# Attention values one step later, one shared group norm per step, and q spread ahead of its DRAM round trip

## The chip, the cores and the metric

The kernel runs on one core of a Trainium2 chip. The metric is device time in microseconds, the median of 3 runs; lower is better.

## The reference

Four residual layers on 16 images of 16x16 pixels and 128 channels, each behind a group norm `_gn` of 32 groups (4 channels and all pixels of an image):

```python
x = x + _L0_conv_ref(_gn(x), L0_conv_w_qkv, L0_conv_w_out, L0_conv_b_out)    # linear attention, 8 heads of 16
x = x + _L1_conv_ref(_gn(x), L1_conv_qkv_w, L1_conv_qkv_b, L1_conv_bias_table)
x = x + _L2_conv_ref(_gn(x), L2_conv_kernel, L2_conv_bias)    # 3x3 convolution, 8 groups, bias, relu
x = x + _L3_conv_ref(_gn(x), L3_conv_W)                       # 3x3 convolution, 32 groups

# the core of _L1_conv_ref: 4 windows of 8x8 pixels, 16 heads of 8
qkv = (part @ qkv_w.T + qkv_b).reshape(n * NW, WS, 3, N_HEAD, HEAD_DIM)
q, k, v = (qkv[:, :, 0] * SCALE, qkv[:, :, 1], qkv[:, :, 2])
attn = jnp.einsum('wihd,wjhd->whij', q, k)
attn = attn.reshape(n, NW, N_HEAD, WS, WS) + bias[None, None] + MASK[None, :, None]
attn = jax.nn.softmax(attn, axis=-1).reshape(n * NW, N_HEAD, WS, WS)
out = jnp.einsum('whij,wjhd->wihd', attn, v).reshape(n * NW, WS, c)
```

## The kernel before

Channels lie on the partitions, and an image is 256 columns. The work is a software pipeline of 22 steps over 16 images with seven stages (GN0, LIN, WQK, WSM, WPV, CV2, CV3): in a full step every stage works on another image, and each engine has one fixed order of work, tied to the others by semaphores. The window attention computes the scores twice (`guard_scores` for the row maxima, then `scores` with the maximum as an added row), exponentiates them on ScalarE, and multiplies them by the values in fp16 high and low parts. The low part of the probabilities, p - p_hi, is taken on GpSimd and, for a quarter, on VectorE. q and k go through DRAM to be stacked by head quadrant; q is spread over its heads behind that, half on VectorE and half on ScalarE. Each of the four group norms has its own moment matmul on TensorE, its own small operations on VectorE, and its own power on GpSimd.

Of the kernel before, what the change touches and what calls it, by code (L numbers as in the profile page):

```python
# [26 lines left out]
ALU = mybir.AluOpType  # L27
# [8 lines left out]
TAP = 3  # L36
# [10 lines left out]
VW = HD + 1  # L47
# [8 lines left out]
LOW_CUT = HEADS * WS // 2  # L56
GN_ON_ACT = (0, 2)
STEPS = IMAGES + CV3
UNROLL = 3
FIRST_FULL = CV3 + 1  # L60

CONSTS = [("ident", C), ("group_avg", C), ("group_sum", C), ("head_block", C), ("head_of_quad", QH),
          ("mirror", WS), ("twice_ident", WS), ("mask", NW * WS)]
# [10 lines left out]
def build(nc, x, w_qkv0, wq0_t, w_out0, b_out0, w_qkv1_t, b_qkv1, table, w2, b2, w3, consts, out,  # L74
          qk_dram, pad2_dram, pad3_dram):
    cols, n_const = const_columns()
    with ExitStack() as ctx:
# [6 lines left out]
        def sem(name):  # L84
# [12 lines left out]
        conv2_b = sb("conv2_b", [C, 1])  # L97
# [7 lines left out]
        minus_half = sb("minus_half", [C, 1])  # L105
# [5 lines left out]
        neg_var = sb("neg_var", [C, 4])  # L111
# [17 lines left out]
        qk_split = sb("qk_split", [C, 4, PIX], F16)  # L129
        q_stack = sb("q_stack", [STACK, QUADS, PIX], F16)  # L130
        k_stack = sb("k_stack", [C, QUADS, PIX], F16)

        q_spread = sb("q_spread", [C, QUADS, NW, QH, WS], F16)
        v_rows = sb("v_rows", [2 * WS, 2, HEADS, HD])

        v_hi = sb("v_hi", [2 * WS, 2, 2, HEADS, VW], F16)
        v_lo = sb("v_lo", [2 * WS, 2, 2, HEADS, VW], F16)
# [5 lines left out]
        p_rsum = sb("p_rsum", [2 * WS, 2, PAIRS, 2])  # L143
# [4 lines left out]
        relu2 = sb("relu2", [C, PIX])  # L148
# [16 lines left out]
        s_qk = sem("qk_stored")  # L165
# [11 lines left out]
        STACKS_SET = 5  # L177
        TABLES_SET = 3
        BIAS_STEPS = 3
        names = ("kv0 kmax kexp ket ktok ctxp ctxs krs mp ms gp gs yp x1 "  # L180
                 "qkp qkhi qklo qspd qspa v1p vr vhi vlo sa0 sa1 max0 max1 maxtp maxt "
                 "sb0 sb1 exp0 exp1 plo0 plo1 plo1b pv0 pv1 rs0 rs1 at0 at1 op x2 "
                 "c2p relu x3 c3p outs").split()
        ev = {n: sem("ev_" + n) for n in names}
        gn_ev = [{n: sem(f"gn{i}_{n}") for n in ("bn6", "mv", "mom", "gp", "gm", "nv", "ve", "rstd", "xn")}
                 for i in range(4)]
# [14 lines left out]
        def image(n):  # L201
            return x_all[:, bass.ds(n * PIX, PIX)] if not isinstance(n, int) else x_all[:, n * PIX:(n + 1) * PIX]
# [8 lines left out]
        gn_bank = [bank6, bank5, bank6, bank7]  # L211
        gn_psum = [gn_bank[i][:, PIX + 2 * i:PIX + 2 * i + 2] for i in range(4)]
        s_b = [bank01, bank23]
        pv_psum = [bank01[:, 0:PAIRS * 2 * 2 * VW], bank23[:, 0:PAIRS * 2 * 2 * VW]]
        pv_view = [p.rearrange("p (h w c) -> p h w c", h=PAIRS, w=2) for p in pv_psum]
        v1_psum = bank23[:, 512:512 + 2 * C]
# [5 lines left out]
        q_psum, k_psum = bank6[:, 0:PIX], bank6[:, PIX:2 * PIX]  # L222
        c3_psum, c2_psum, out_psum = bank7[:, 0:PIX], bank7[:, 0:PIX], bank7[:, 0:PIX]

        class Step:


            def __init__(self, t, counts=None):
                self.t, self.counts, self.register = t, counts, counts is not None

            def on(self, stage):
                return self.register or 0 <= self.t - stage < IMAGES

            def before(self, stage):

                return self.register or 0 < self.t - stage < IMAGES + 1 or self.t - stage > IMAGES

            def first(self, stage):

                return not self.register and self.t == stage  # L240
# [4 lines left out]
            def this(self, stage):  # L245

                return self.counts[stage] if self.register else self.t - stage + 1

            def last(self, stage):

                return self.counts[stage + 1] if self.register else min(self.t - stage, IMAGES)

        def low_part(eng, wx, cut):

            return eng.tensor_tensor(p_lo[:, wx, cut], p[:, wx, cut], p_hi[:, wx, cut], ALU.subtract)  # L255
# [18 lines left out]

        def ready(eng):


            eng.wait_ge(s_setup_dve, 1)
# [5 lines left out]
        def _(sp):  # L284
# [16 lines left out]
            for dst, src in [(win_w[:], w_qkv1_t), (win_b[:], b_qkv1), (conv2_w[:], w2), (conv2_b[:], b2),  # L301
                             (conv3_w[:], w3)]:
                sp.dma_start(dst, src).then_inc(s_w, 16)
# [4 lines left out]

            by_quadrant = qk_dram.rearrange("(g p) part n -> part p g n", g=QUADS)
# [8 lines left out]
            def load_copies(stack, parts, loaded):  # L318

                for c, part in enumerate(parts):  # L320
                    sp.dma_start(stack[QC * c:QC * (c + 1)], by_quadrant[part]).then_inc(loaded, 16)

            def step(st):
                n = st.image(CV3)
                dst = out[:, bass.ds(sp.snap(sp.to_reg(n * PIX)), PIX)] if st.register else out[:, n * PIX:(n + 1) * PIX]
                if st.on(WSM):
                    ready(sp)
                    sp.wait_ge(ev["maxt"], st.this(WSM))
                    row = q_spread[STACK:STACK + 1].rearrange("p g w r i -> p (g w r i)")
                    sp.dma_start(row.rearrange("p (a c) -> p a c", a=MAXIMA), max_t[:]).then_inc(s_maxrow, 16)  # L330
                if st.on(WQK):
                    ready(sp)
                    sp.wait_ge(ev["qklo"], st.this(WQK))
                    if st.before(WQK):
                        sp.wait_ge(s_q_stack, 16 * COPIES * st.last(WQK))
                        sp.wait_ge(s_k_stack, 16 * COPIES * st.last(WQK))
                    sp.dma_start(qk_dram, qk_split[:]).then_inc(s_qk, 16)
                    sp.wait_ge(s_qk, 16 * st.this(WQK))
                    if st.before(WQK):
                        sp.wait_ge(ev["qspd"], st.last(WQK))  # L340
                        sp.wait_ge(ev["qspa"], st.last(WQK))
                    load_copies(q_stack, (0, 0, 1), s_q_stack)
                if st.on(WPV):
                    ready(sp)
                    sp.wait_ge(gn_ev[2]["xn"], st.this(WPV))
                    if st.on(CV2):
                        sp.wait_ge(s_stack[2], 16 * TAP * st.this(CV2))
                    sp.dma_start(pad2_dram, xn2[:].rearrange("p y x -> p (y x)")).then_inc(s_pad[2], 16)
                if st.on(WQK):
                    if st.on(WSM):  # L350
                        sp.wait_ge(ev["sb1"], st.this(WSM))
                    load_copies(k_stack, (2, 3, 2), s_k_stack)
                if st.on(WPV):
                    sp.wait_ge(s_pad[2], 16 * st.this(WPV))
                    if st.on(CV2):
                        sp.wait_ge(ev["c2p"], st.this(CV2))
                    load_shifts(2, stack2, pad2_dram)
                if st.on(CV2):
                    ready(sp)
                    sp.wait_ge(gn_ev[3]["xn"], st.this(CV2))  # L360
                    if st.on(CV3):
                        sp.wait_ge(s_stack[3], 16 * TAP * st.this(CV3))
                    sp.dma_start(pad3_dram, xn3[:].rearrange("p y x -> p (y x)")).then_inc(s_pad[3], 16)
                    sp.wait_ge(s_pad[3], 16 * st.this(CV2))
                    if st.on(CV3):
                        sp.wait_ge(ev["c3p"], st.this(CV3))
                    load_shifts(3, stack3, pad3_dram)
                if st.on(CV3):
                    ready(sp)
                    sp.wait_ge(ev["outs"], st.this(CV3))  # L370
                    sp.dma_start(dst, out_sb[:]).then_inc(s_out, 16)

            over_steps(sp, step)
            sp.wait_ge(s_out, 16 * IMAGES)
            sp.wait_ge(s_qk, 16 * IMAGES)
# [5 lines left out]
        def _(pe):  # L381
# [11 lines left out]
            def scores(wx):  # L393

                for b in range(2):
# [4 lines left out]
                    for g in (2 * b, 2 * b + 1):  # L400
                        for half in range(2):
                            part = slice(WS * half, WS * half + WS)
                            w = 2 * wx + half
                            mm = pe.matmul(s_b[wx][part, PIX * g:PIX * g + PIX], k_stack[:, g, window(w)],  # L404
                                           q_spread[:, g, w].rearrange("p r i -> p (r i)"),
# [3 lines left out]
            def guard_scores(c, dst):  # L409

                for g in (2 * c, 2 * c + 1):
                    for w in range(NW):
                        for r in range(2):
                            at = ((g % 2) * 8 + w * 2 + r) * WS
                            h = QH * g + 2 * r
                            pe.matmul(dst[:, at:at + WS],  # L416
                                      q_spread[0:STACK, g, w, 2 * r:2 * r + 2, :].rearrange("p r i -> p (r i)"),
                                      k_stack[0:STACK, g, window(w)], start=True, stop=False)
                            mm = pe.matmul(dst[:, at:at + WS], bias[:, w, h * WS:(h + 2) * WS],  # L419
# [3 lines left out]
            def values(wx):  # L423

                for hp in range(PAIRS):
                    dst = pv_view[wx][:, hp]
                    sl = slice(2 * WS * hp, 2 * WS * (hp + 1))
                    vh, vl = (t[:, wx, :, 2 * hp:2 * hp + 2, :].rearrange("p w h c -> p w (h c)") for t in (v_hi, v_lo))
# [5 lines left out]
            def group_moments(i):  # L434
                return pe.matmul(gn_psum[i], c_("group_sum" if i in GN_ON_ACT else "group_avg"), moments[:, i, :], start=True, stop=True)  # L435

            def step(st):
                if st.on(WSM):
                    if st.first(WSM):
# [6 lines left out]
                    if st.before(WSM):  # L446
                        pe.wait_ge(ev["at0"], st.last(WSM))
# [559 lines left out]
```

## Time and profile before

| | before |
|---|---|
| median of 3 runs | 405.36 us (403.58 to 405.64) |
| the profiled execution's own time | 405.73 us |
| its span, instructions | 403.9 us, 10034 |
| TensorE busy (matmul) | 300.0 us, 74% |
| VectorE busy | 282.9 us, 70% |
| ScalarE busy | 189.4 us, 47% |
| GpSimd busy | 116.7 us, 29% |
| granted TensorE clock, mean | 0.829 |
| DMA | 38.50 MB, 33.4% of 16 engines |

Busy time is the time in which an instruction of the engine runs; the span is the profiled stretch of the program. Matmul ends are modelled, so a busy TensorE isn't one at its peak.

### The profile page before, as it was taken

Reading aid. Unit: us, or ns where it says so; the run is one execution under the profiler, and the core shown is the slowest. Engines: PE = TensorE matmul, PEld = TensorE weight load, DVE = VectorE, ACT = ScalarE, POOL = GpSimd, SP = SyncE. Lnnn points to the kernel's source line nnn. Section 1 sums busy time; section 2 is a strip of 40 time slices with the busy share of each in tenths; the row PEclk is TensorE's granted clock in tenths of the full one; section 3 lists DMA queues with packets and bytes.
Section 4 is the critical chain, followed back from the end, with each engine's and each line's share of the span. In section 5 each row is a group of like instructions: output and inputs, shape, how many; then the busy total and the mean of one; then the engine's idle time right before and its main releaser. Section 6 shows DMA issues by size and latency. Waiting matters only on the chain. (4 is left out here: it accounts for less than half of the span.)

```text
span 403.9 us, 10034 instructions
## 1 busy us (share of the span) xinstructions
PE 300.0 (74%) x3632; PEld 230.1 (57%) x3632; DVE 282.9 (70%) x723; ACT 189.4 (47%) x418; POOL 116.7 (29%) x172
## 2 busy tenths in 40 slices
PE   0755287796888888888888888888897967676362
PEld 0444266584858585857575757575767664534120
DVE  2176749787878787878787878787969686854320
ACT  2423164838382828282828282828283717250000
POOL 8062013415050505050515141414232223131100
PEclk9999996969696969696969696969696969887555
DMA  6702010223334342425252424252525252504232
GB/s 177 219 0 65 2 52 16 80 54 105 96 101 112 94 120 85 128 79 135 71 141 82 133 82 131 74 140 66 147 66 149 64 148 69 145 19 127 83 80 75
DMA packets 40848, 38.50 MB, mean 95 GB/s; under 512 B 5600, under 2 KB 38112, under 8 KB 40800
## 3 DMA queue, kind: packets, MB, share of 16 engines
q1 hardware_dynamic: 40800, 37.87, 33.4%
q8 instruction: 29, 0.48, 0.5%
q14 instruction: 19, 0.16, 0.1%
HBM read 26.12 MB, written 11.60 MB: 93 GB/s over the span
## 5 line engine op out<-in xcount | busy, mean ns | idle before, releaser
L904 POOL TENSOR_SCALAR var_eps<-neg_var 128x1 f32<-128x1 f32 x64 | 12.6, 196 | 265.5 <-DVE neg_var L612 264.2
L416 PE MATMUL bank<-k_stack,q_spread 96*128 96x64 f16 x512 | 56.2, 240 | 16.0 <-DVE attn L640 8.4
L623 DVE TENSOR_SCALAR xn<-x_all,group_mom,rstd 128x256 f32<-128x256 f32 x64 | 58.9, 921 | 13.0 <-POOL rstd L908 12.6
L389 PE MATMUL bank<-stack,conv_w 128*32 128x256 f32 x768 | 55.8, 429 | 13.4 <-DMA stack<-xn_scratch 10.4
L416 PEld LDWEIGHTS bank<-k_stack,q_spread 96*128 96x128 f16 x512 | 54.2, 129 | 17.3 <-issue 17.3
L419 PE MATMUL bank<-mirror,bias 128*128 128x64 f16 x512 | 56.6, 241 | 0.0
L419 PEld LDWEIGHTS bank<-mirror,bias 128*128 128x128 f16 x512 | 54.5, 130 | 0.0
L255 POOL TENSOR_TENSOR p_lo<-p,p_hi 128x1024 f16<-128x1024 f32 (+1 forms) x32 | 52.8, 1669 | 3.0 <-ACT p_hi L790 3.0
L389 PEld LDWEIGHTS bank<-stack,conv_w 128*32 128x32 f32 x768 | 25.8, 119 | 32.9 <-issue 12.9
L435 PE MATMUL bank<-moments,cst 128*128 128x2 f32 x128 | 24.6, 262 | 25.5 <-DVE moments L601 17.6
L881 ACT ACTIVATE k_exp<-bank,neg_kmax 128x256 f32<-128x256 f32 x16 | 7.6, 474 | 76.0 <-DVE neg_kmax L753 76.0
L651 DVE TENSOR_REDUCE neg_max<-bank 128x16 f16<-128x1024 f32 x32 | 39.0, 1218 | 5.6 <-PE bank L419 4.1
L435 PEld LDWEIGHTS bank<-moments,cst 128*128 128x128 f32 x128 | 21.1, 207 | 35.8 <-DVE moments L601 23.6
L908 POOL TENSOR_TENSOR rstd<-var_eps,minus_half 128x1 f32<-128x1 f32 x64 | 37.3, 582 | 5.6 <-POOL var_eps L904 0.4
L790 ACT ACTIVATE p<-bank 128x1024 f32<-128x1024 f32 x32 | 32.8, 1025 | 12.8 <-PE bank L404 12.8
L872 ACT ACTIVATE q_spread<-q_stack,cst 96x1024 f16<-96x1024 f16 x32 | 34.9, 1143 | 2.9 <-DMA q_stack<-qk_scratch 2.9
L790 ACT ACTIVATE p_hi<-bank 128x1024 f16<-128x1024 f32 x32 | 32.9, 1028 | 0.0
L429 PE MATMUL bank<-v_hi,p_hi 128*128 128x36 f16 x256 | 24.7, 187 | 10.6 <-DVE p_lo L255 7.4
L429 PEld LDWEIGHTS bank<-v_hi,p_hi 128*128 128x128 f16 x256 | 23.0, 107 | 13.2 <-DVE p_lo L255 9.1
L553 PE MATMUL bank<-xn,lin_w 128*128 128x256 f32 x32 | 12.8, 484 | 21.8 <-DVE xn L623 21.8
L398 PE MATMUL bank<-bias,mirror 128*64 128x512 f16 x128 | 25.5, 395 | 1.0 <-DMA q_spread<-max_t 1.0
L707 DVE TENSOR_TENSOR x_all<-relu,x_all 128x256 f32<-128x256 f32 x16 | 6.8, 425 | 26.8 <-ACT relu L855 26.8
(85 smaller groups left out, 673.4 us busy)
## 6 DMA issues: line engine op xcount, KB each, us to landing
stack<-xn_scratch SPq DMA_DIRECT2D x96, 161.0 KB, 3.0
xn_scratch<-xn SPq DMA_DIRECT2D x32, 162.0 KB, 2.8
qk_scratch<-qk_split SPq DMA_DIRECT2D x16, 256.0 KB, 2.0
q_stack<-qk_scratch SPq DMA_DIRECT2D x48, 64.0 KB, 2.0
k_stack<-qk_scratch SPq DMA_DIRECT2D x48, 64.0 KB, 2.1
x_all<-in_x SPq DMA_DIRECT2D x4, 512.0 KB, 5.8
out_ct<-out_sb SPq DMA_DIRECT2D x16, 128.0 KB, 2.9
table_raw<-in_table SPq DMA_DIRECT2D x16, 32.0 KB
```

The source lines that it names most:

```text
L255: return eng.tensor_tensor(p_lo[:, wx, cut], p[:, wx, cut], p_hi[:, wx, cut], ALU.subtract)
L389: mm = pe.matmul(dst[QC * g:QC * (g + 1)], weights[:, dy, g, :], stack[:, g, dy:dy + SIDE, 0:SIDE], start=(dy == 0), stop=(dy == TAP - 1))
L398: pe.matmul(s_b[wx][part, 512 * b:512 * b + 512], mirror16[:], bias[:, 2 * wx + half, 512 * b:512 * b + 512], start=True, stop=False)
L416: pe.matmul(dst[:, at:at + WS], q_spread[0:STACK, g, w, 2 * r:2 * r + 2, :].rearrange("p r i -> p (r i)"), k_stack[0:STACK, g, window(w)], ...
L419: mm = pe.matmul(dst[:, at:at + WS], bias[:, w, h * WS:(h + 2) * WS], mirror16[:], start=False, stop=True)
L429: pe.matmul(dst, p_hi[:, wx, sl], vh, start=True, stop=False)
L435: return pe.matmul(gn_psum[i], c_("group_sum" if i in GN_ON_ACT else "group_avg"), moments[:, i, :], start=True, stop=True)
L623: dve.tensor_scalar(xn[i], rows(src) if i >= 2 else src, group_mom[:, i, 0:1], rstd[:, i:i + 1], ALU.subtract, ALU.mult).then_inc(e["xn"], 1)
L651: dve.tensor_reduce(neg_max[:, cut], (bank01, bank23)[c][:].rearrange("p (a j) -> p a j", j=WS), AX_X, ALU.max, negate=True).then_inc(ev[f ...
L790: return act.activation(dst[:, wx, :], s_b[wx][:], ACT.Exp, scale=SCALE)
L872: i = act.activation(q_spread[0:STACK, :, :, r, :].rearrange("p g w i -> p (g w) i"), q_stack[:].rearrange("p g (w i) -> p (g w) i", w=NW) ...
L908: pool.tensor_tensor(rstd[:, i:i + 1], var_eps[:, i:i + 1], minus_half[:], ALU.pow).then_inc(e["rstd"], 1)
```

## The change

- The values' matmuls and the division move from stage WSM to stage WPV of the next step, and run there ahead of the output matmul and of the residual.
- v is kept as high and low parts with two buffers, by pairs of heads and one column of ones, straight from PSUM.
- The division works on 128 partitions: one reciprocal, one small product with a mask of the own head, one multiplication (before: eight operations on 64 partitions).
- One moment matmul, one evacuation, one square, one subtraction and one power serve the norms of all four stages, late in the step. The sums of norms 0 and 3 are taken on ScalarE (before: 0 and 2).
- VectorE spreads q over its heads ahead of the store to DRAM: the store of q goes from 128 to 512 KB an image, each of its three loads from 64 to 256 KB. k has its own scratch. Both stacks have two buffers.
- GpSimd takes the low parts alone, and behind all norm applications of the step.
- The bias of convolution 2 comes in as a weight row against a row of ones, and its relu and residual are one operation on VectorE.

```diff
@@ TensorE, one step
-                    guard_scores(0, bank01).then_inc(ev["sa0"], 1)
...
-                    guard_scores(1, bank23).then_inc(ev["sa1"], 1)
...
+                    wait(pe, ev["exp0"], st.last(WSM))
+                    guard_scores(0, buf).then_inc(ev["g0"], 1)
+                if st.on(WQK):
...
+                    pe.matmul(q_psum, win_w[:, 0:C], xn1[:], start=True, stop=True)
+                    pe.matmul(k_psum, win_w[:, C:2 * C], xn1[:], start=True, stop=True).then_inc(ev["qkp"], 1)
+                if st.on(WSM):
+                    wait(pe, ev["exp1"], st.last(WSM))
+                    guard_scores(1, buf).then_inc(ev["g1"], 1)
...
+                    pe.wait_ge(ev["max1"], st.this(WSM))
...
+                    pe.transpose(maxt_psum, neg_max[:], ident16[:]).then_inc(ev["maxtp"], 1)
...
+                if st.on(WPV):
+                    pe.wait_ge(ev["vlo"], st.this(WPV))
+                    pe.wait_ge(ev["plo0"], st.this(WPV))
...
+                    values(0, st.image(WPV) % 2)
+                    pe.wait_ge(ev["plo1"], st.this(WPV))
+                    values(1, st.image(WPV) % 2).then_inc(ev["pv"], 1)
...
+                    scores(0, buf).then_inc(ev["sb0"], 1)
...
+                    pe.matmul(y_psum, lin_all[:], xn0[:], start=True, stop=True).then_inc(ev["yp"], 1)
+                if st.on(WPV):
+                    pe.wait_ge(ev["attn"], st.this(WPV))
...
+                    scores(1, buf).then_inc(ev["sb1"], 1)
...
                     conv(c3_psum, conv3_w, stack3).then_inc(ev["c3p"], 1)
+                if st.norms():
+                    for i, stage in NORMS:
+                        if st.on(stage):
+                            pe.wait_ge(gn_ev[i]["mom"], st.this(stage))
...
+                    pe.matmul(norm_psum, c_("group_avg"), moments[:].rearrange("p s m -> p (s m)"),
+                              start=True, stop=True).then_inc(batch_ev["gp"], 1)
                 if st.on(GN0):
                     pe.wait_ge(gn_ev[0]["xn"], st.this(GN0))
...
                     pe.matmul(k0_psum, lin_w[:, C:2 * C], xn0[:], start=True, stop=True)
...
-                if st.on(WSM):
-                    pe.wait_ge(ev["vlo"], st.this(WSM))
-                    for wx in range(2):
-                        pe.wait_ge(ev[f"plo{wx}"], st.this(WSM))
...
-                        values(wx).then_inc(ev[f"pv{wx}"], 1)
@@ VectorE
+            def gn_variances(st):
+
+                e, n = batch_ev, st.t + 1
+                dve.wait_ge(e["gp"], n)
+                dve.tensor_tensor(group_mom[:].rearrange("p s m -> p (s m)"), norm_psum, c_("zero_eps"),
+                                  ALU.add).then_inc(e["gm"], 1)
+                dve.wait_ge(e["gm"], n)
+                dve.tensor_tensor(mean_sq[:], group_mom[:, :, 0], group_mom[:, :, 0], ALU.mult).then_inc(e["sq"], 1)
+                dve.wait_ge(e["sq"], n)
+                wait(dve, e["rstd"], n - 1)
+                dve.tensor_tensor(var_eps[:], group_mom[:, :, 1], mean_sq[:], ALU.subtract).then_inc(e["ve"], 1)
...
+            def normalise(st):
+
+                n = st.this(WPV)
+                dve.wait_ge(ev["pv"], n)
+                dve.reciprocal(p_rsum[:], pv_cols[:, :, 2 * HD]).then_inc(ev["rs"], 1)
+                dve.wait_ge(ev["rs"], n)
+                dve.tensor_tensor(p_scale[:], p_rsum[:].unsqueeze(2).to_broadcast([2 * WS, 4 * PAIRS, 2]),
+                                  c_("own_head").unsqueeze(1).to_broadcast([2 * WS, 4 * PAIRS, 2]),
+                                  ALU.mult).then_inc(ev["scale"], 1)
...
+                dve.tensor_tensor(attn[:].rearrange("p x w h q d -> p (x w h) q d"),
+                                  pv_cols[:, :, 0:2 * HD].rearrange("p a (q d) -> p a q d", q=2),
+                                  p_scale[:].unsqueeze(3).to_broadcast([2 * WS, 4 * PAIRS, 2, HD]),
+                                  ALU.mult).then_inc(ev["attn"], 1)
...
+                    for r in range(QH):
+                        i = dve.tensor_scalar(q_nat[:, :, :, r, :].rearrange("p c w i -> p (c w) i"),
+                                              q_split[:].rearrange("p c (w i) -> p (c w) i", w=NW),
+                                              c_("head_of_quad")[:, r:r + 1], None, ALU.mult)
@@ GpSimd, one step
+                if st.norms():
+                    pool.wait_ge(batch_ev["ve"], st.t + 1)
...
+                    pool.tensor_tensor(rstd[:], var_eps[:], minus_half[:], ALU.pow).then_inc(batch_ev["rstd"], 1)
+                if st.on(WSM):
+                    for i, stage in NORMS:
+                        if st.on(stage):
+                            pool.wait_ge(gn_ev[i]["xn"], st.this(stage))
+                    for wx in range(2):
+                        pool.wait_ge(ev[f"exp{wx}"], st.this(WSM))
+                        wait(pool, ev["pv"], st.last(WSM))
+                        pool.tensor_tensor(p_lo[:, wx, :], p[:, wx, :], p_hi[:, wx, :],
+                                           ALU.subtract).then_inc(ev[f"plo{wx}"], 1)
@@ SyncE, one step
+                    sp.dma_start(k_dram, k_split[:]).then_inc(s_k_nat, 16)
+                    sp.wait_ge(ev["spread"], st.this(WQK))
...
+                    sp.dma_start(q_dram, q_nat[:].rearrange("p c w r i -> p c (w r i)")).then_inc(s_q_nat, 16)
...
+                    load_copies(q_spread[:, buf].rearrange("p g w r i -> p g (w r i)"), q_dram, (0, 0, 1), s_q_stack)
```

## Rows read from the trace of the kernel before

**Rows 1.** Busy time by engine, 180 to 320 us: sum and instructions, clock, DMA.

```profile
core 0: us, PE busy (x) PEld busy (x) DVE busy (x) ACT busy (x) POOL busy (x), PEclk, DMA share, GB/s
180.00:320.00 140.00, 119.77 (x1549) 94.96 (x1549) 112.53 (x302) 77.38 (x176) 41.06 (x64) 0.83 0.38 107
```

**Rows 2.** TensorE by line, 180 to 320 us: busy us, mean ns | idle before, releaser.

```profile
L416 PE MATMUL bank<-k_stack,q_spread 96*128 96x64 f16 x224 | 24.6, 240 | 4.0 <-DVE attn L640 4.0
L429 PE MATMUL bank<-v_hi,p_hi 128*128 128x36 f16 x112 | 10.8, 187 | 2.7 <-DVE p_lo L255 2.7
L435 PE MATMUL bank<-moments,cst 128*128 128x2 f32 x54 | 9.7, 250 | 6.4 <-DVE moments L601 6.4
L553 PE MATMUL bank<-xn,lin_w 128*128 128x256 f32 x14 | 4.9, 431 | 7.2 <-DVE xn L623 7.2
```

**Rows 3.** Timelines of VectorE and GpSimd in one full step: start, us, operation.

```profile
199.28 1.97 DVE L623 TENSOR_SCALAR xn<-x_all,group_mom,rstd 128x256 f32<-128x256 f32 x1
...
209.29 1.22 DVE L651 TENSOR_REDUCE neg_max<-bank 128x16 f16<-128x1024 f32 x1
...
218.59 0.42 DVE L623 TENSOR_SCALAR xn<-x_all,group_mom,rstd 128x256 f32<-128x256 f32 x1 [0.46 <-POOL rstd L908]
...
198.97 3.30 POOL L255 TENSOR_TENSOR p_lo<-p,p_hi 128x1024 f16<-128x1024 f32 x2
```

More of the change, by code:

```diff
@@ L201, in image @@
         def image(n):
-            return x_all[:, bass.ds(n * PIX, PIX)] if not isinstance(n, int) else x_all[:, n * PIX:(n + 1) * PIX]
+            return x_all[:, n * PIX:(n + 1) * PIX]
         def interior(t):
@@ L245, in this, with norms, wait @@
             def this(self, stage):
-                return self.counts[stage] if self.register else self.t - stage + 1
+                return self.t - stage + 1
             def last(self, stage):
-                return self.counts[stage + 1] if self.register else min(self.t - stage, IMAGES)
-        def low_part(eng, wx, cut):
-            return eng.tensor_tensor(p_lo[:, wx, cut], p[:, wx, cut], p_hi[:, wx, cut], ALU.subtract)
+                return max(0, min(self.t - stage, IMAGES))
+            def norms(self):
+                return any(self.on(stage) for _, stage in NORMS)
+        def wait(eng, s, count):
+            if count > 0:
+                eng.wait_ge(s, count)
         def window_bias(eng, w, by, n):
@@ L338, in step @@
[L338 to L342, printed above, removed]
+                    wait(sp, s_k_stack, 16 * COPIES * st.last(WQK))
+                    sp.dma_start(k_dram, k_split[:]).then_inc(s_k_nat, 16)
+                    sp.wait_ge(ev["spread"], st.this(WQK))
+                    wait(sp, s_q_stack, 16 * COPIES * st.last(WQK))
@@ L373, in _ @@
-            over_steps(sp, step)
+            for t in range(STEPS):
+                step(Step(t))
             sp.wait_ge(s_out, 16 * IMAGES)
-            sp.wait_ge(s_qk, 16 * IMAGES)
+            sp.wait_ge(s_q_nat, 16 * IMAGES)
+            sp.wait_ge(s_k_nat, 16 * IMAGES)
             for s in s_pad.values():
@@ L391, in conv, with scores @@
                 return mm
-            def scores(wx):
+            def scores(wx, buf):
                 for b in range(2):
@@ L432, in values @@
                 return mm
-            def group_moments(i):
-                return pe.matmul(gn_psum[i], c_("group_sum" if i in GN_ON_ACT else "group_avg"), moments[:, i, :], start=True, stop=True)
             def step(st):
                 if st.on(WSM):
+                    buf = st.image(WSM) % 2
                     if st.first(WSM):
@@ new lines, in step @@
+                if st.on(WPV):
+                    pe.wait_ge(ev["attn"], st.this(WPV))
+                    if st.on(CV2):
+                        pe.wait_ge(ev["x3"], st.this(CV2))
+                    for w in range(NW):
+                        mm = pe.matmul(rows(out_psum)[:, w % 2 * WIN:(w % 2 + 1) * WIN, w // 2 * WIN:(w // 2 + 1) * WIN],
+                                       attn[:, w // 2, w % 2].rearrange("p h q d -> p (h q d)"),
+                                       c_("twice_ident"), start=True, stop=True)
+                    mm.then_inc(ev["op"], 1)
@@ L542, in step @@
-                if st.on(CV3):
-                    pe.wait_ge(s_stack[3], 16 * TAP * st.this(CV3))
-                    if st.on(CV2):
-                        pe.wait_ge(gn_ev[3]["gm"], st.this(CV2))
-                    else:
-                        pe.wait_ge(ev["outs"], st.last(CV3))
-                    conv(c3_psum, conv3_w, stack3).then_inc(ev["c3p"], 1)
+                    elif st.on(CV2):
+                        pe.wait_ge(ev["x3"], st.this(CV2))
+                    else:
+                        wait(pe, ev["outs"], st.last(CV3))
@@ L645, in row_maxima @@
             def row_maxima(st, c):
-                dve.wait_ge(ev[f"sa{c}"], st.this(WSM))
-                if c == 0 and st.before(WSM):
-                    dve.wait_ge(ev["maxtp"], st.last(WSM))
+                dve.wait_ge(ev[f"g{c}"], st.this(WSM))
+                wait(dve, ev["maxtp"], st.last(WSM))
                 cut = slice(c * MAXIMA // 2, (c + 1) * MAXIMA // 2)
-                dve.tensor_reduce(neg_max[:, cut], (bank01, bank23)[c][:].rearrange("p (a j) -> p a j", j=WS), AX_X,
+                dve.tensor_reduce(neg_max[:, cut], s_b[c][:].rearrange("p (a j) -> p a j", j=WS), AX_X,
@@ L668, in step @@
                 if st.on(WSM):
                     row_maxima(st, 0)
+                if st.on(WQK):
+                    dve.wait_ge(ev["qkhi"], st.this(WQK))
+                    for i, (psum, split) in enumerate(((q_psum, q_split), (k_psum, k_split))):
+                        r = dve.scalar_tensor_tensor(split[:, 1], psum, win_b[:, i:i + 1], split[:, 0],
+                                                     ALU.add, ALU.subtract)
+                    r.then_inc(ev["qklo"], 1)
+                if st.on(WSM):
@@ L715, in step @@
-                if st.on(WPV):
-                    gn_apply(st, 2, WPV, s_pad[2], 16 * st.last(WPV) if st.before(WPV) else None)
                 if st.on(LIN):
@@ L723, in step @@
+                if st.on(CV3):
+                    dve.wait_ge(ev["c3p"], st.this(CV3))
+                    wait(dve, s_out, 16 * st.last(CV3))
+                    dve.tensor_tensor(out_sb[:], c3_psum, image(st.image(CV3)), ALU.add).then_inc(ev["outs"], 1)
                 if st.on(GN0):
-                    gn_apply(st, 0, GN0, ev["yp"], st.this(LIN) if st.on(LIN) else None)
+                    gn_apply(st, 0, GN0, ev["yp"], st.this(LIN) if st.on(LIN) else 0)
                 if st.on(LIN):
-                    gn_stats(st, 1, LIN, ev["x1"])
+                    gn_apply(st, 1, LIN, ev["v1p"], st.this(WQK) if st.on(WQK) else 0)
@@ L727, in step @@
+                if st.on(WPV):
+                    gn_apply(st, 2, WPV, s_pad[2], 16 * st.last(WPV))
                 if st.on(CV2):
[L728 to L736 removed]
@@ L770, in step @@
                     window_bias(dve, 2, VECTOR, TABLES_SET)
-                    dve.wait_ge(s_w, 16 * 5)
+                    dve.wait_ge(s_w, 16 * 4)
                 if st.first(WQK):
+                    window_bias(dve, 3, VECTOR, TABLES_SET + BIAS_STEPS)
                     window_bias(dve, 1, VECTOR, TABLES_SET + 2 * BIAS_STEPS)
-            over_steps(dve, step)
+            for t in range(STEPS):
+                step(Step(t))
         @block.scalar
@@ L792, in gn_sums @@
-            def gn_sums(st, i, stage):
-                e = gn_ev[i]
-                if st.before(stage):
-                    act.wait_ge(e["gp"], st.last(stage))
-                act.activation(summed[:, i, 0], image(st.image(stage)), ACT.Copy, accum_out=moments[:, i, 0:1])
-                act.activation(summed[:, i, 1], image(st.image(stage)), ACT.Square,
-                               accum_out=moments[:, i, 1:2]).then_inc(e["mom"], 1)
-            def step(st):
+                wait(act, ev[f"plo{wx}"], st.last(WSM))
@@ new lines, in softmax_exp @@
+                wait(act, ev["pv"], st.last(WSM))
+                act.activation(p[:, wx, :], s_b[wx][:], ACT.Exp, scale=SCALE)
+                act.activation(p_hi[:, wx, :], s_b[wx][:], ACT.Exp, scale=SCALE).then_inc(ev[f"exp{wx}"], 1)
+            def gn_sums(st, i, stage):
+                wait(act, batch_ev["gp"], st.t)
+                act.activation(summed[:, i, 0], image(st.image(stage)), ACT.Copy, scale=1.0 / PIX,
+                               accum_out=moments[:, i, 0:1])
+                act.activation(summed[:, i, 1], image(st.image(stage)), ACT.Square, scale=PIX ** -0.5,
+                               accum_out=moments[:, i, 1:2]).then_inc(gn_ev[i]["mom"], 1)
@@ new lines, in step @@
+            def step(st):
+                if st.on(WQK):
+                    if st.first(WQK):
+                        act.wait_ge(s_w, 16 * 4)
+                    act.wait_ge(ev["qkp"], st.this(WQK))
+                    wait(act, ev["spread"], st.last(WQK))
+                    wait(act, s_k_nat, 16 * st.last(WQK))
+                    for i, (psum, split) in enumerate(((q_psum, q_split), (k_psum, k_split))):
+                        r = act.activation(split[:, 0], psum, ACT.Identity, bias=win_b[:, i:i + 1])
+                    r.then_inc(ev["qkhi"], 1)
@@ L802, in step @@
                 if st.on(LIN):
                     act.wait_ge(ev["ket"], st.this(LIN))
[L804 to L805 removed]
+                    wait(act, ev["ctxp"], st.last(LIN))
                     act.activation(k_tok[:].rearrange("p a c -> p (a c)"), ket_psum, ACT.Copy).then_inc(ev["ktok"], 1)
[L807 to L815 removed]
@@ L842, in step @@
                     act.wait_ge(ev["mp"], st.this(LIN))
-                    if st.before(LIN):
-                        act.wait_ge(ev["gp"], st.last(LIN))
+                    wait(act, ev["lp"], st.last(LIN))
                     act.activation(ctx_wo[:], m_psum, ACT.Copy, scale=k_rsum[:]).then_inc(ev["ms"], 1)
@@ L847, in step @@
                     act.wait_ge(ev["v1p"], st.this(WQK))
-                    if st.on(WSM):
-                        act.wait_ge(ev["vlo"], st.this(WSM))
-                    act.activation(v_rows[:].rearrange("p w h d -> p (w h d)"), v1_psum, ACT.Copy).then_inc(ev["vr"], 1)
+                    wait(act, ev["pv"], st.this(WQK) - 2)
+                    buf = st.image(WQK) % 2
+                    if st.image(WQK) < 2:
+                        act.wait_ge(s_bias[VECTOR], TABLES_SET)
+                    for half in range(2):
+                        part = slice(half * WS, (half + 1) * WS)
+                        r = act.activation(v_hi[part, buf, :, half, :, 0:2 * HD],
+                                           v1_psum[part].rearrange("p (w h d) -> p w h d", w=2, h=PAIRS), ACT.Copy)
@@ L851, in step @@
+                    r.then_inc(ev["vhi"], 1)
+                if st.on(LIN):
+                    act.wait_ge(ev["lp"], st.this(LIN))
+                    wait(act, ev["yp"], st.last(LIN))
+                    act.activation(lin_all[:], g_psum, ACT.Copy).then_inc(ev["ls"], 1)
                 if st.on(CV2):
-                    act.wait_ge(ev["c2p"], st.this(CV2))
-                    if st.before(CV2):
-                        act.wait_ge(ev["x3"], st.last(CV2))
-                    act.activation(relu2[:], c2_psum, ACT.Relu, bias=conv2_b[:]).then_inc(ev["relu"], 1)
+                    act.wait_ge(ev["x3"], st.this(CV2))
+                    gn_sums(st, 3, CV2)
@@ L884, in step @@
                     act.activation(v_tok[:].rearrange("p a c -> p (a c)"), v0_psum, ACT.Copy)
-            over_steps(act, step)
+            for t in range(STEPS):
+                step(Step(t))
         @block.gpsimd
@@ L928, in step @@
                 if st.first(LIN):
                     window_bias(pool, 0, GPSIMD, 0)
-            over_steps(pool, step)
+            for t in range(STEPS):
+                step(Step(t))
 def shape_constants():
@@ L976, in stacked @@
                 full[dx * QC + p:dx * QC + p + per, :, o // QC, o % QC] = w[:, dx, :, o].T
+        if bias is not None:
+            full[STACK, 0] = bias.reshape(QUADS, QC)
         return full
```

522 lines of the change are left out of this document (154 added, 368 removed).

## The prediction, made before the change was run

> Between 180 and 320 us seven full steps run (224 of the first score matmuls, 32 a step), so a step takes 20.0 us. TensorE is busy for 17.1 us of it, VectorE for 16.1, ScalarE for 11.1, GpSimd for 5.9 [rows 1, 2]. TensorE sets the pace; its order of work is fixed, so what counts is its own work and the waits between.
>
> Own work: four moment matmuls of 0.25 us become one, which saves 0.75 us a step; everything else is only reordered. Waits in a step: 0.9 us for moments, 1.0 us for the normalised input of the first qkv, 0.6 us for the attention output before the next scores, 0.4 us for the low parts [rows 2]. Moments and low parts should stop costing anything, and scores no longer wait for the division. Two waits come in. The shared norm sits right ahead of the key and value matmuls, so its whole chain (evacuation, squares, power, apply) is exposed: I estimate 1.7 us in place of 1.0. And the maxima's transpose has only the short key transposes between it and the second maximum of 1.22 us [rows 3]: about 1.0 us. The waits stay at the 2.9 us between 20.0 and 17.1, the work goes to 16.4: 19.3 us a step.
>
> VectorE gets slack: an application took 1.97 us beside 3.30 us of GpSimd's subtractions, against 0.42 us for another alone, and the change puts that subtraction behind the applications [rows 3]. This protects the forecast rather than adding to it. DMA traffic grows by 0.96 MB a step on a share of 0.38 [rows 1]; it has most of a step to land.
>
> Sixteen steps at 0.7 us give 11 us; a longer q round trip once in the fill, and both subtractions on GpSimd in the drain, give back about 1 us. So 395 us.
>
> The strongest way to the other side: the exposed norm chain and the wait for the maxima each cost 0.7 us more a step than I allow, and the time is 413 us.
>
> I predict 394.5 us, 8 in 10 between 380 and 408; faster 0.76, same 0.07, slower 0.17.

## The result and the profile after

The change made the kernel slower.

| | before | changed |
|---|---|---|
| median of 4 runs | 404.71 us (403.58 to 405.64) | 418.76 us (415.44 to 422.72) |
| ratio to before | | 1.0325, 95% interval 1.0235 to 1.0415 |
| the profiled execution's own time, its span | 405.73, 403.9 us | 421.68, 419.9 us |
| TensorE, VectorE, ScalarE, GpSimd busy | 300.0, 282.9, 189.4, 116.7 us | 286.6, 217.9, 145.6, 107.7 us |
| granted TensorE clock, mean | 0.829 | 0.819 |
| DMA moved | 38.50 MB | 54.11 MB |

The ratio is taken over fast executions, those within 1.5% of their kernel's fastest, and the profiled one of the changed kernel lies just outside. Every engine is busy for less time and the kernel takes longer, so the time went into waits. From the page of the changed kernel (busy tenths in 40 equal slices of the span, and the DMA queue):

```profile
span 419.9 us, 9202 instructions
PE   0336347868687878787878787878786968565342
DVE  2137564555555656565656565656575672531210
PEclk9998566886979997898889888988898896885565
q1 hardware_dynamic: 42960, 53.54, 47.2%
```

VectorE runs mostly at 5 to 6 tenths in the middle, the granted clock mostly at 8 to 9, and the DMA engines' share rose from 33.4% to 47.2%. The lowest slices lie at the head and at the end.

Where the 16.0 us between the two profiled spans lie can be read from one operation that every attention step has once, VectorE's copy of the transposed maxima. Its first and last start cut the span into head, 15 steps and end:

| kernel | head | 15 steps (one) | end | span |
|---|---|---|---|---|
| before | 54.6 | 298.0 (19.87) | 51.3 | 403.9 |
| changed | 63.3 | 299.4 (19.96) | 57.2 | 419.9 |

In the middle, where steps are full, six of them take 122.8 us before and 122.9 after: 20.47 and 20.49 us each. The forecast saving isn't there, and 8.7 us are lost at the head and 5.9 at the end; these, with 1.4 us over the 15 steps, make up the 16.0. First the full steps, by engine: the kernel before over six steps, then the changed kernel over six steps and over the stretch of [rows 1] (columns as there).

```profile
core 0: us, PE busy (x) PEld busy (x) DVE busy (x) ACT busy (x) POOL busy (x), PEclk, DMA share, GB/s
170.96:293.80 122.84, 105.52 (x1363) 82.95 (x1364) 98.82 (x266) 69.56 (x157) 38.51 (x60) 0.83 0.38 105
```

```profile
183.49:306.43 122.94, 98.55 (x1327) 77.52 (x1328) 74.60 (x205) 53.21 (x132) 31.33 (x18) 0.88 0.58 154
...
180.00:320.00 140.00, 111.55 (x1521) 87.28 (x1519) 85.91 (x238) 61.23 (x151) 33.71 (x21) 0.89 0.59 154
```

A step's TensorE work went from 17.59 to 16.43 us, and its waits from 2.88 to 4.07. TensorE's waits in those six steps, changed kernel (total us, times, longest):

```profile
PE bank L523 <- DVE xn L572: 13.1, 6, 2.2
PE bank L447 <- DVE neg_max L596: 10.2, 6, 1.7
PE bank L369 <- DVE x_all L651: 1.0, 6, 0.2
```

The four waits of [rows 2] are gone or merged: there are two long ones instead, 2.18 us for the normalised input of the key matmul (1.03 before) and 1.70 us for the second maxima. The first is a chain of short operations, in the timelines of TensorE, VectorE and GpSimd:

```profile
214.03 0.39 PE L517 MATMUL bank<-moments,cst 128*128 128x8 f32 x2
216.61 0.96 PE L523 MATMUL bank<-xn,lin_w 128*128 128x256 f32 x2 [2.19 <-DVE xn L572]
...
214.46 0.17 DVE L558 TENSOR_TENSOR group_mom<-bank,cst 128x8 f32<-128x8 f32 x1 [1.07 <-PE bank L517]
214.66 0.16 DVE L561 TENSOR_TENSOR mean_sq<-group_mom 128x4 f32<-128x4 f32 x1
214.86 0.16 DVE L564 TENSOR_TENSOR var_eps<-group_mom,mean_sq 128x4 f32<-128x4 f32 x1
216.14 1.38 DVE L572 TENSOR_SCALAR xn<-x_all,group_mom,rstd 128x256 f32<-128x256 f32 x4 [0.78 <-POOL rstd L787]
...
215.10 1.01 POOL L787 TENSOR_TENSOR rstd<-var_eps,minus_half 128x4 f32<-128x4 f32 x1 [14.11 <-DVE var_eps L564]
```

Four applications now take 1.38 us together, where one took 1.97 before [rows 3]: VectorE is relieved, as forecast, but it isn't what the step waits for. TensorE's clock in the same step (window, TensorE busy):

```profile
203.40:206.60 3.20, 3.20 (x56) 3.14 (x57) 2.17 (x9) 0.00 (x0) 0.00 (x0) 0.50 0.32 93
206.60:214.40 7.80, 7.63 (x90) 4.94 (x89) 4.43 (x13) 5.99 (x12) 0.00 (x0) 1.00 0.70 195
214.40:216.60 2.20, 0.02 (x1) 0.00 (x0) 1.29 (x6) 0.01 (x1) 1.01 (x1) 1.00 0.15 52
216.60:220.80 4.20, 4.19 (x41) 3.95 (x42) 1.98 (x5) 0.84 (x3) 2.96 (x2) 0.59 0.28 90
```

A granted clock of 0.50 is the lower of the two levels, 1.2 GHz. In this step it comes right behind the wait for the maxima (201.4 to 203.1 us, ahead of the first row), and again right behind the 2.2 us in which TensorE did nothing (0.59 is the mean of a window that is partly at it). "TensorE: Matmul & The Clock Gate" of the Trainium skill, section "What's actually happening", names these two levels and says that the clock follows TensorE's recent activity; these rows agree.

### The profile page after: what moved, and what is told of

Read it like the earlier page. It is cut to its first block and busy times, and to the rows that moved or that the text cites. A ratio compares the mean times of both kernels' runs of the same rounds, so it can differ in the third digit from the quotient of the medians.

```text
span 419.9 us, 9202 instructions
## 1 busy us (share of the span) xinstructions
PE 286.6 (68%) x3546; PEld 216.2 (51%) x3546; DVE 217.9 (52%) x578; ACT 145.6 (35%) x354; POOL 107.7 (26%) x66
## 2 busy tenths in 40 slices
DMA packets 43002, 54.11 MB, mean 129 GB/s; under 512 B 5712, under 2 KB 34128, under 8 KB 42960
## 3 DMA queue, kind: packets, MB, share of 16 engines
q1 hardware_dynamic: 42960, 53.54, 47.2%
## 5 line engine op out<-in xcount | busy, mean ns | idle before, releaser
L787 POOL TENSOR_TENSOR rstd<-var_eps,minus_half 128x4 f32<-128x4 f32 x21 | 21.2, 1009 | 275.1 <-DVE var_eps L564 275.0
L795 POOL TENSOR_TENSOR p_lo<-p,p_hi 128x1024 f16<-128x1024 f32 x32 | 67.4, 2127 | 24.5 <-DVE xn L572 24.5
L396 PEld LDWEIGHTS bank<-k_stack,q_spread 96*128 96x128 f16 x512 | 44.3, 114 | 9.4 <-issue 8.5
L399 PE MATMUL bank<-mirror,bias 128*128 128x64 f16 x512 | 46.0, 214 | 0.0
L399 PEld LDWEIGHTS bank<-mirror,bias 128*128 128x128 f16 x512 | 43.2, 113 | 2.9 <-issue 0.7
L572 DVE TENSOR_SCALAR xn<-x_all,group_mom,rstd 128x256 f32<-128x256 f32 x64 | 25.0, 449 | 24.2 <-POOL rstd L787 24.2
L409 PE MATMUL bank<-v_hi,p_hi 128*128 128x34 f16 x256 | 23.7, 189 | 7.1 <-POOL p_lo L795 7.1
L703 ACT ACTIVATE summed<-x_all 128x256 f32<-128x256 f32 x32 | 13.1, 410 | 42.6 <-DVE x_all L632 42.6
L384 PE MATMUL bank<-q_spread,k_stack 128*64 128x256 f16 x256 | 26.3, 288 | 0.0
L410 PE MATMUL bank<-v_lo,p_hi 128*128 128x34 f16 x256 | 23.3, 187 | 0.0
```

The costliest lines, as they stand in the source:

```text
L396: pe.matmul(s_b[c][:, at:at + WS], q_spread[0:STACK, buf, g, w, 2 * r:2 * r + 2, :].rearrange("p r i -> p (r i)"), k_stack[0:STACK, buf, g ...
L399: mm = pe.matmul(s_b[c][:, at:at + WS], bias[:, w, h * WS:(h + 2) * WS], mirror16[:], start=False, stop=True)
L409: pe.matmul(dst, p_hi[:, wx, sl], vh, start=True, stop=False)
L572: dve.tensor_scalar(xn[i], rows(src) if i >= 2 else src, group_mom[:, i, 0:1], rstd[:, i:i + 1], ALU.subtract, ALU.mult).then_inc(gn_ev[i] ...
L787: pool.tensor_tensor(rstd[:], var_eps[:], minus_half[:], ALU.pow).then_inc(batch_ev["rstd"], 1)
L795: pool.tensor_tensor(p_lo[:, wx, :], p[:, wx, :], p_hi[:, wx, :], ALU.subtract).then_inc(ev[f"plo{wx}"], 1)
```

## The experiments

Each kernel is the changed one with the edit shown. The comparisons are with the kernel before on the same chip, whose median was 403.86 us for the first four and 404.03 for the last two.

**The zeroing on GpSimd later.**

```diff
-            for t in (k_stack, q_spread, stack2, stack3):
+            for t in (k_stack, stack2, stack3):
                 pool.memset(t[STACK:], 0.0).then_inc(s_setup_pool, 1)
...
+            def rest_of_setup():
+
+                pool.wait_ge(batch_ev["rstd"], 1)
+                pool.memset(q_spread[STACK:], 0.0).then_inc(s_setup_pool, 1)
+                pool.wait_ge(s_setup_pool, 4)
+                pool.memset(k_stack[STACK:STACK + 1], 1.0).then_inc(s_setup_pool, 1)
+                pool.memset(stack2[STACK:STACK + 1], 1.0).then_inc(s_setup_pool, 1)
+                pool.wait_ge(s_setup_pool, STACKS_SET)
...
                     pool.tensor_tensor(rstd[:], var_eps[:], minus_half[:], ALU.pow).then_inc(batch_ev["rstd"], 1)
+                if st.first(GN0):
+                    rest_of_setup()
```

> The changed kernel with one thing moved: on GpSimd the zeroing of the two-buffered q stack and the two rows of ones come behind the first power of the shared norm, not ahead of it. Theory (start-up): the first normalised image comes 5.9 us later in the changed kernel than before (15.68 against 9.82 us) because GpSimd is still zeroing; the delay is carried to the end, so this kernel should take about 5.5 us less than the changed one (413 against 418.8) and its first normalised image should start near 10 us. Rival: the start is bound by VectorE's bias tables, which end at 56.2 us in any case; then nothing is gained.

420.32 us (419.94 to 421.99), ratio 1.041 (1.039 to 1.043): nothing gained. The rows say why. GpSimd and VectorE of this kernel:

```profile
8.94 1.02 POOL L792 TENSOR_TENSOR rstd<-var_eps,minus_half 128x4 f32<-128x4 f32 x1 [4.18 <-DVE var_eps L564]
10.01 6.92 POOL L781 MEMSET q_spread<- 32x8192 f16 x1
...
9.99 7.09 DVE L572 TENSOR_SCALAR xn<-x_all,group_mom,rstd 128x256 f32<-128x256 f32 x1 [1.23 <-POOL rstd L792]
```

The application (the operation that normalises the image) began at 9.99 us, as expected, but stood for 7.09 us until the zeroing beside it ended. The delay was moved, not removed. "SBUF — State Buffer" of the Trainium skill, section "Who interferes with whom", says that a VectorE operation in a two-port mode and a GpSimd operation exclude each other for the whole instruction; these two rows fit that, though VectorE's began 0.02 us ahead of the zeroing and was still the one held up.

**The next step's first half pass ahead of the key and value matmuls.**

```diff
                     guard_scores(0, buf).then_inc(ev["g0"], 1)
+                if st.t > 0 and not st.first(WSM):
+                    keys_values(Step(st.t - 1))
...
-                if st.on(GN0):
-                    pe.wait_ge(gn_ev[0]["xn"], st.this(GN0))
...
-                    pe.matmul(k0_psum, lin_w[:, C:2 * C], xn0[:], start=True, stop=True)
```

> The changed kernel with one thing moved on TensorE: the first half of the next step's first score pass is issued ahead of this step's key and value matmuls of layer 0, so that 1.7 us of work lies in the 2.2 us for which TensorE waited for the first normalised input. Theory (exposed norm chain): the step shortens by 1.3 to 1.7 us, from 20.5 to about 19.0, and the kernel takes 394 to 399 us. Rival (TensorE is not what the steps wait for, but DMA with 3 MB a step, or the granted clock, or GpSimd): the wait moves elsewhere and the time stays within 2 us of 418.8.

409.09 us (408.14 to 411.25), ratio 1.014 (1.011 to 1.017). Three steps of 57.48 us: 19.16 each (19.26 over ten), TensorE's waits 3.45. TensorE's waits over these three:

```profile
PE bank L462 <- DVE neg_max L602: 5.1, 3, 2.0
PE bank L396 <- issue: 4.7, 3, 1.7
PE bank L369 <- DVE x_all L657: 0.5, 3, 0.2
```

The wait for the normalised input is gone, and 1.6 us of another stands ahead of the half pass. "issue" names no releaser; by the times it is most likely the load of q: its three transfers were issued from 263.14 us on, they land in 4.5 us (median), and the pass began at 269.02. A step got 1.33 us shorter and not 1.3 to 1.7 us of waits lighter: the waits fell by 0.6 us, the busy time by 0.7, at a granted clock of 0.91. The whole kernel came to 409 us and not to 394 to 399. So the wait was a real cost, and the rival is partly right: another stands close behind it.

**Both halves of the first pass adjacent again.**

```diff
@@ TensorE
+                if st.on(WSM):
+                    wait(pe, ev["exp1"], st.last(WSM))
+                    guard_scores(1, buf).then_inc(ev["g1"], 1)
                 if st.on(WQK):
...
                     pe.matmul(k_psum, win_w[:, C:2 * C], xn1[:], start=True, stop=True).then_inc(ev["qkp"], 1)
-                if st.on(WSM):
-                    wait(pe, ev["exp1"], st.last(WSM))
-                    guard_scores(1, buf).then_inc(ev["g1"], 1)
@@ VectorE
+                if st.on(WSM):
+                    row_maxima(st, 1)
...
+                    dve.tensor_copy(max_t[:], maxt_psum).then_inc(ev["maxt"], 1)
                 if st.on(WQK):
                     dve.wait_ge(ev["qkhi"], st.this(WQK))
...
-                if st.on(WSM):
-                    row_maxima(st, 1)
...
-                    dve.tensor_copy(max_t[:], maxt_psum).then_inc(ev["maxt"], 1)
```

> The changed kernel with TensorE's order of the kernel before restored in one place: both halves of the first score pass, then the q and k matmuls (VectorE takes both maxima and then the low parts of q and k). Theory (exposed maxima): the 1.7 us for which the transpose of the maxima waited for the second maximum fall to under 0.5, the step shortens by 1.2 to 1.6 us, and the kernel takes 396 to 401 us. Rival: the low parts of q and k come later, the value matmuls of the projection wait for them instead, and less than 0.5 us a step is gained (over 411 us).

394.53 us (392.44 to 396.52), ratio 0.976 (0.972 to 0.980): 24 us below the changed kernel. The edit moves two things together, TensorE's second half pass and VectorE's second maximum, and no run separates them. Six full steps of this kernel, then its waits in them, then the clock in one step:

```profile
174.14:287.29 113.15, 90.42 (x1327) 70.38 (x1327) 73.48 (x204) 52.65 (x134) 31.31 (x18) 0.95 0.65 171
```

```profile
PE bank L523 <- DVE xn L572: 13.1, 6, 2.2
PE bank L447 <- ACT k_tok L721: 6.5, 6, 1.1
PE bank L378 <- DMA q_spread<-max_t: 1.2, 3, 0.5
```

```profile
211.50:221.40 9.90, 9.72 (x144) 7.00 (x144) 7.20 (x23) 6.41 (x15) 0.00 (x0) 1.00 0.70 181
221.40:223.60 2.20, 0.02 (x1) 0.03 (x1) 1.32 (x6) 0.00 (x0) 1.01 (x1) 1.00 0.28 83
223.60:229.20 5.60, 4.52 (x78) 4.02 (x78) 3.67 (x6) 2.31 (x9) 4.21 (x2) 1.00 0.31 94
```

A step takes 18.86 us, 1.63 less. A gain of about this size was foreseen, its make-up wasn't. The wait ahead of the transpose fell only from 1.70 to 1.08 us (now for ScalarE's copy of the transposed keys), all waits together from 4.07 to 3.79. The other 1.36 us are TensorE's busy time, 16.43 to 15.07 us for the same instructions: the clock was granted at 0.95 in place of 0.88. In the step shown it stays at 2.4 GHz through the same 2.2 us of idleness, and the step takes 17.7 us; in the next, behind the same idleness, it falls, and that one takes 20.0. The stretch behind the last copy of the maxima is 54.3 us in place of 57.2, so this edit gives back 2.9 us of the end as well.

**Both moves together.** The edits of the last two runs in one kernel.

> Both moves of TensorE's order together (first half of the next first pass ahead of the key and value matmuls; both halves adjacent ahead of q and k). If the two waits are the whole of what the steady step lost, the savings add: about 3 us a step, 17.5 us a step, 373 to 380 us. If another limit stands close behind (GpSimd's two subtractions of 4.2 us before the values, the DMA of the maxima, the clock), the two together give clearly less than the sum, 382 us or more.

399.37 us (395.55 to 404.18), ratio 0.985 (0.980 to 0.991): the savings don't add, and it isn't faster than with the adjacent halves alone. Four steps of 74.12 us make 18.53 each; "issue" ahead of the scores takes 7.6 us of them, 1.9 a step, where the wait for the input was 2.2. Once the halves are adjacent, filling that wait only uncovers the next.

**No zeroing of the q and k stacks.**

```diff
-            for t in (k_stack, q_spread, stack2, stack3):
+            for t in (stack2, stack3):
                 pool.memset(t[STACK:], 0.0).then_inc(s_setup_pool, 1)
...
-                            mm = pe.matmul(s_b[wx][part, PIX * g:PIX * g + PIX], k_stack[:, buf, g, window(w)],
-                                           q_spread[:, buf, g, w].rearrange("p r i -> p (r i)"),
+                            mm = pe.matmul(s_b[wx][part, PIX * g:PIX * g + PIX], k_stack[0:STACK + 1, buf, g, window(w)],
+                                           q_spread[0:STACK + 1, buf, g, w].rearrange("p r i -> p (r i)"),
```

> The changed kernel with the scores contracted over 97 partitions in place of 128, so that GpSimd has no q and k stacks to zero at the start (the rows under them are not read). Moving that zeroing behind the first power won nothing: VectorE's first application then ran for 7.09 us beside it. Theory (start-up): the 5.9 us by which the first normalised image came later are this zeroing, ahead of VectorE or beside it; without it the application starts near 10 us and takes 0.4, the first copy of the maxima moves from 63.3 to about 57.5 us, and the kernel takes about 413 us. Rival: the head is bound by the loads or by the bias tables; the copy of the maxima stays at 62 us or later and the kernel above 416.5.

415.12 us (413.23 to 418.74), ratio 1.026 (1.022 to 1.030). The first application as VectorE's timeline has it:

```profile
10.20 0.41 DVE L572 TENSOR_SCALAR xn<-x_all,group_mom,rstd 128x256 f32<-128x256 f32 x1 [1.23 <-POOL rstd L786]
```

It came at 10.20 us in place of 15.68, and the first copy of the maxima at 58.1 in place of 63.3. So leaving out the zeroing of both stacks gives back 5.2 of the 8.7 us at the head. Not all of that zeroing is new: it took 0.95 and 3.51 us in the kernel before and takes 1.80 and 6.92 now, and the rows of ones add 2.0 us more. The time fell by 3.6 us in the medians, which the spread of the two kernels' executions does not separate (413.2 to 418.7 against 415.4 to 422.7), and by 5.2 against the run with the zeroing moved, which it does. The full steps are as in the changed kernel, 20.5 us with waits of 4.06.

**Three places at once.** No zeroing of the q and k stacks, adjacent halves, one bias table ahead of the first maximum of the keys, and the shared moments ahead of convolution 3 where stage WQK is off:

```diff
@@ VectorE
+                if st.first(WQK):
+                    window_bias(dve, 3, VECTOR, TABLES_SET + BIAS_STEPS)
                 if st.on(GN0):
                     dve.wait_ge(ev["kv0"], st.this(GN0))
@@ TensorE
+                drain = not st.on(WQK)
+                if st.norms() and drain:
...
+                    pe.matmul(norm_psum, c_("group_avg"), moments[:].rearrange("p s m -> p (s m)"),
+                              start=True, stop=True).then_inc(batch_ev["gp"], 1)
                 if st.on(CV3):
                     conv(c3_psum, conv3_w, stack3).then_inc(ev["c3p"], 1)
-                if st.norms():
+                if st.norms() and not drain:
```

> The same without the zeroing, and with three more places changed, each read in its own stretch of the profile: both halves of the first score pass adjacent (the full steps), the bias table of window 3 made ahead of the first maximum of the keys of its step (the head), and in the steps without stage WQK the shared moment matmul ahead of convolution 3 (the end). If start, full steps and end lose their time independently: the first copy of the maxima at about 55.5 us, full steps of 18.4 to 18.9 us, and 2 to 3 us less behind the last copy of the maxima than the 54.3 us of the kernel with adjacent halves alone; 384 us in all. If they share one limit (the later start only hid a wait), the sum stays above 390.

389.78 us (385.25 to 390.67), ratio 0.963 (0.956 to 0.969). By stretch: head 56.0 us (58.1 without the bias move), 15 steps 278.2 us (18.55 each; 276.9 with adjacent halves alone), end 54.7. By these stretches head and steps nearly add: the head is 7.5 us shorter than with adjacent halves alone and the profiled span 5.8. The order at the end won nothing (54.3 without it), so that idea falls. The kernel takes 5.8 us more than I expected, 2 to 3 of them at the end; the rest is that my sum rested on the low side of its step. At 389.78 us it lies just under the 390 that I had set for a shared limit, so the total alone doesn't decide between the two.

## Why the prediction was wrong

I forecast 394.5 us and a gain of 0.7 us in each of 16 full steps; the change takes 418.76 us, ratio 1.0325 to before. The gain is missing because full steps take 20.49 us, as before (20.47), and the loss against the kernel before lies at the head (8.7 us) and the end (5.9 us). The main cause of the missing gain is the order of work: with the q and k matmuls between the two halves of the first score pass (the one for the row maxima), the transpose of the maxima waits 1.70 us a step for the second maximum, and TensorE works at the lower clock for longer than it has to. With the two halves put back side by side on TensorE, the two maxima with them on VectorE, and nothing else altered, the kernel takes 394.53 us, ratio 0.976 to before: faster than before, where the change as it stands is slower. Of these 24 us, about 22 lie in the steps and 3 at the end, and none at the head. That this time falls on the 394.5 us of the forecast is chance.

- **"TensorE sets the pace, VectorE's relief protects rather than adds": held.** VectorE's work fell from 16.5 to 12.4 us a full step (98.82 and 74.60 us in six), its applications from 921 to 449 ns each, and the step stayed at 20.5 us.
- **"Waits stay at 2.9 us a step": the step that failed first.** They grew from 2.88 to 4.07 us, which takes all that the own work gave. I sized the exposed norm chain (ahead of the key and value matmuls) at 1.7 us and it takes 2.18: the power over four columns takes 1.01 us (0.58 for one column before), and the hand-overs between the engines add 0.3 us in all. I sized the wait for the maxima at 1.0 us and it takes 1.70: the second half starts only behind q and k, so its maximum of 1.22 us has 0.4 us of key transposes to hide behind, and VectorE takes the low parts of q and k ahead of it (they start at 201.09 and 201.49 us, the maximum at 201.88 and the transpose at 203.15). A timeline in the new order, written out by engine, would have shown both. I had also put a step of the kernel before at 20.0 us, by counting seven steps into a window of 140 us; it is 20.47.
- **"Own work goes to 16.4 us": the number was met, about half of the way by the work and half by the clock.** It came from 17.59 to 16.43 us. That is the mean of two kinds of step that alternate in the changed kernel. One full step before, then two neighbours of the changed kernel (window, its length, TensorE, weight loads, VectorE, ScalarE and GpSimd busy, granted clock, DMA share, GB/s):

```profile
211.88:232.35 20.47, 17.59 (x228) 13.83 (x229) 16.47 (x45) 11.59 (x27) 6.42 (x10) 0.83 0.37 106
```

```profile
224.47:244.41 19.94, 15.88 (x222) 12.34 (x222) 12.39 (x35) 8.94 (x22) 5.22 (x3) 0.91 0.57 151
244.41:265.45 21.04, 16.98 (x222) 13.51 (x222) 12.47 (x34) 8.85 (x22) 5.22 (x3) 0.84 0.57 149
```

At about the same clock (0.83 and 0.84) the work is 0.61 us less. So the three moment matmuls left out are worth 0.5 to 0.6 us, an estimate, against the 0.75 forecast. The other 0.55 of the 1.16 us or a little more are the clock, which the sum didn't have: at 0.91 TensorE is busy for another 1.10 us less.
- **What the clock costs: left out.** The two neighbours above do the same work with the same waits, 4.06 us, and differ by 1.10 us, all of it TensorE's busy time. With the halves adjacent the waits fall by 0.28 us a step, but the same instructions take 1.36 us less, as the clock goes from 0.88 to 0.95. In its best steps, at full clock throughout, a step takes 17.7 us. What in the order keeps the clock up stays open: it isn't the sum of the waits alone, as the neighbours show.
- **"The exposed chain": a real cost with a floor behind it.** With the first half of the next score pass issued into that wait the kernel takes 409.1 us, 9.7 us less; with adjacent halves as well, 399.4 us, no gain over the halves alone. Most likely the load of q, now 256 KB three times and 4.5 us from issue to landing, comes next.
- **"About 1 us is given back in fill and drain": the second step that failed.** It is 14.6 us. At the head, 8.7: GpSimd zeroes the two-buffered q stack for 6.92 us ahead of the first power (3.51 with one buffer), and the first normalised image comes at 15.68 us in place of 9.82. Without the zeroing of the q and k stacks the head is 5.2 us shorter and the kernel takes 415.1 us. Zeroing later, beside VectorE, won nothing (420.3 us), as the application then stood for 7.09 us. With one bias table made ahead of the key maximum (and the halves adjacent) the head is another 2.1 us shorter; the last 1.4 us stay open.
- **The end, 5.9 us, is explained from the traces for the most part.** TensorE's order in the steps reaches into it: with the halves adjacent it is 54.3 us in place of 57.2, with the last output matmuls 20.9 us behind the last copy of the maxima, and with the first half of the next score pass issued into the wait for the input it is 55.1. How the order acts so far out stays open. In the step after the last scores, the kernel before and the changed one, each from TensorE's and then from VectorE's timeline:

```profile
368.06 1.94 PE L489 MATMUL bank<-cst,attn 128*128 128x64 f32 x8 [2.02 <-DVE out_sb L760]
370.80 2.79 PE L389 MATMUL bank<-stack,conv_w 128*32 128x256 f32 x24 [0.79 <-DVE x_all L693]
373.51 0.59 PE L435 MATMUL bank<-moments,cst 128*128 128x2 f32 x2
...
377.07 0.41 DVE L623 TENSOR_SCALAR xn<-x_all,group_mom,rstd 128x256 f32<-128x256 f32 x1 [0.36 <-POOL rstd L908]
```

```profile
386.66 1.94 PE L492 MATMUL bank<-cst,attn 128*128 128x64 f32 x8 [0.64 <-DVE x_all L632]
389.27 2.79 PE L369 MATMUL bank<-stack,conv_w 128*32 128x256 f32 x24 [0.67 <-DVE x_all L651]
391.98 0.60 PE L517 MATMUL bank<-moments,cst 128*128 128x8 f32 x2
...
394.30 0.74 DVE L572 TENSOR_SCALAR xn<-x_all,group_mom,rstd 128x256 f32<-128x256 f32 x2 [0.78 <-POOL rstd L787]
```

The output matmuls (128x64) come behind convolution 2, and not ahead of it, and the norm of their result behind convolution 3. GpSimd's subtractions start at 377.25 us, behind the applications of the norm, though the exponentials ended at 374.89, and take 4.2 us together. These last output matmuls start 24.0 us behind the last copy of the maxima (386.66 and 362.68 us), in place of 15.5 (368.06 and 352.57). From the application to VectorE's last operation, the kernel before takes another 24.6 us and the changed one 23.3. Moving the moment matmul ahead of convolution 3 in those steps changed nothing (54.7 us behind the last maxima, against 54.3 without), so that order isn't the cost; the other two (the output matmuls behind convolution 2, the subtractions behind the applications) weren't run, and how they share it stays open.

The prediction's strongest way to the other side, 0.7 us more for each of the two waits and 413 us, named the right two places; they cost 0.5 and 0.7 us more. Its sum is off, as 1.4 us in 16 steps make 22 us and thus 417. It had the direction, and nothing of head and end, so that 413 us lies near the measured time is luck.

## What to carry to other kernels

When a change reorders the engine that sets the pace, write the new order out with the measured durations, engine by engine, before adding up what it removes: work saved on VectorE counted for nothing here, and two exposed waits of about 2 us each took all that TensorE had saved. Put independent work between a result and its reader, and don't split a pair of producers around a third task. Count head and end separately: doubling a buffer doubles its zeroing, and a norm shared by several stages can make the ready ones wait for the last.

## What the runs showed of the hardware

- The same TensorE instructions took 16.43 us a step at a granted clock of 0.88 and 15.07 us at 0.95, while the waits differed by 0.28 us: a change of the order can be worth several times the wait that it removes. In the changed kernel alone, steps with the same waits of 4.06 us took 21.04 us at 0.84 and 19.94 at 0.91 in turn.
- A VectorE tensor_scalar of 128x256 fp32, from and to SBUF, took 0.41 us alone and 7.09 us beside a GpSimd memset of 6.92 us. A memset writes only, and still it holds the other up.
- GpSimd's memset went by the columns, not the partitions. In the changed kernel:

```profile
0.72 1.80 POOL L774 MEMSET k_stack<- 32x2048 f16 x1 [0.29 <-POOLq L865]
2.47 6.92 POOL L774 MEMSET q_spread<- 32x8192 f16 x1
...
11.57 1.80 POOL L776 MEMSET k_stack<- 1x2048 f16 x1
```

- GpSimd's power took 0.58 us for one column of 128 partitions and 1.01 us for four.
